# Moving quantiser units between the stages of a one-core cross-attention and FFN kernel, with the quantiser's steps in another order

## The chip, the core and the metric

The program runs on one core of a Trainium2 chip. It is one launch: a cross-attention layer with a router behind it, then a quantised matmul and a gated FFN whose three weight matrices are quantised to 16 levels and back on the chip. The metric is the device time of one execution in microseconds. The kernel before took 3158.2 us (median of 3 runs, 3157.79 to 3158.3).

## The reference, cut to what matters

```python
# x: (2, 512, 1024), ctx_4096: (2, 1024, 1024)
h = layernorm(x); x = x + attention(h, ctx, wq, wk, wv, wo)     # 32 query heads, 8 key/value heads of 128, rotary
h = layernorm(x); w_sum, w_dense = top8(softmax(h @ router_w.T + router_b))   # 64 experts
x = x + h * w_sum + w_dense @ expert_bias
x = x + fake_quant(layernorm(x)) @ fake_quant(ctx)       # round(v / s + z) clipped to 0..255, minus z, times s
w1, w2, w3 = nf4_quant_dequant(w1), nf4_quant_dequant(w2), nf4_quant_dequant(w3)
x = x + (silu(layernorm(x) @ w1.T) * (layernorm(x) @ w2.T)) @ w3.T     # hidden size 2752

def nf4_quant_dequant(w):                 # blocks of 64 numbers
    absmax = max(abs(block))
    idx = searchsorted(bounds, block / absmax)      # 15 bounds, 16 levels
    return NF4_CODE[idx] * absmax
```

## The kernel before, in words

All matrix products run in fp32 as three fp32r matmuls: each operand is split into a high part (a copy by ScalarE) and a low part (the difference, by VectorE or GpSimd), and `split_matmul` (L132 to L134) multiplies high by high, low by high and high by low. So almost every tile that TensorE reads needs a ScalarE copy and a subtraction before it.

There are three stages, each with its own loop per engine; engines meet only through semaphores, and each engine takes its instructions in the order in which they are written.

**Front.** 128 tiles of 24 matmuls (128x512) for K, V and Q. A key or query tile ("rotation tile") is copied out by ScalarE (`copy`, L608), turned by VectorE (`rotate`, L658, L659) and by GpSimd (L728, L731); a value tile (16 to 31 and 48 to 63) is only copied out. GpSimd also makes the low part of each head's weights (`low`, L714, tile `fr_wl`) one head ahead. The four PSUM banks of `fr_acc` go round, so TensorE can be up to four tiles ahead of the copies. Inputs are transposed on TensorE (L764) between tiles.

**Attention.** 256 steps of scores, softmax, transposes and value products.

**Tail.** A list of 392 slots. Slots 0 to 127 are `project` slots: one of 32 heads of the output projection for one of four sweeps, 12 matmuls each. A head's two inputs (256 KB each) go through a ring of four (`ring`); ScalarE copies the high part (`high`, L1634), and the low part is made by VectorE for odd heads (L1736) and by GpSimd for even ones (L1912). Between them, 16 context rows are scaled, clipped and rounded to codes (`scale_context`, `clip_context`, `round_context`), and from slot 64 and 128 on the `Chain` of each batch (layernorm, router, codes, quantised product, last layernorm) puts its pieces into later slots by number. Slots 128 to 391 are the FFN: `gate` slots (12 matmuls) and `down` slots (12 matmuls), with transposes of the weights between them.

**The quantiser (`Nf4`)** works through 65 units of 128x1024 weights. A unit is loaded; VectorE takes the block maxima (`max_vector`, L212 to L219); GpSimd divides (`norm_gpsimd`, L224); then come 7 steps in which ScalarE writes a ramp (Relu, L241) and VectorE clips and adds it (L262 for the first, L265 for the others); VectorE subtracts the sum from the input (L268), ScalarE takes the Sign of that (L245) and bends the sum in three Prelu folds (L250), VectorE puts both together (L271, L273), and GpSimd multiplies the maxima back (`finish_gpsimd`, L278). ScalarE issues 11 instructions for a unit, VectorE 13, GpSimd 2. Tiles are `fr_nf_*`, `at_nf_*`, `tl_nf`/`tl_above`/`tl_pt`/`tl_am` (slots 0 to 127) and `tl_two` (FFN).

`Spread` deals a stage's unit steps out over its slots by a weight per slot; an engine's loop over the slots issues what stands in the slot. Units before: 34 in the front, 12 in the attention, 8 in the tail's project slots, 11 in its FFN slots. `load_weight` in the FFN waits until the unit with its chunk has been stored (`landed`).

What leads each loop in the tail's first slot is written by hand: VectorE waits for the quantisation constants (`par_in`) and the router's inputs (`ro_in`) before it makes the low part of head 1:

```python
            dve.wait_ge(par_in, 64)
            dve.reciprocal(kq[:, 0:1], par[:, 0:1])
            ...
            dve.wait_ge(k_ready, 1)
            dve.wait_ge(ro_in, 48)
            low(1)
```

## Time and profile before

| | value |
|---|---|
| time, median of 3 runs | 3158.2 us (3157.79 to 3158.3) |
| time of the profiled execution | 3158.93 us |
| its span, first to last instruction | 3157.2 us |
| mean granted TensorE clock | 0.979 |
| TensorE matmuls busy | 2954.9 us (94%) |
| VectorE busy | 2311.9 us (73%) |
| ScalarE busy | 1919.0 us (61%) |
| GpSimd busy | 1094.0 us (35%) |

The span is 1.7 us shorter than the time of the same execution. Busy shares are means over stages that have different limits, so the stages have to be read apart; the front's matmuls run from 21 to 852 us, the attention's from 863 to 1813, the tail's project slots from 1825 to 2287, the FFN's from there to the end.

### The profile page before, as it was taken

How to read it: one execution, taken by the hardware profiler on the slowest of the kernel's cores; microseconds unless marked ns; L12 is line 12 of the kernel's file. 1: busy time of each engine (PE TensorE's matmuls, PEld its weight loads, DVE VectorE, ACT ScalarE, POOL GpSimd, SP SyncE). 2: the span in 40 equal slices, each digit the busy share in tenths (PEclk: the TensorE clock that was granted, in tenths of full speed). 3: DMA queues.
4: the chain of work that ended last, by engine and by line, in shares of the span. 5: the costliest groups of instructions: out<-in, count | busy, mean ns of one | idle time of the engine just before them, and what ended most of it. 6: DMA issues, size and time to landing. Idle time of an engine off the chain costs nothing. (4 is left out here: it accounts for less than half of the span.)

```text
span 3157.2 us, 39853 instructions
## 1 busy us (share of the span) xinstructions
PE 2954.9 (94%) x14326; PEld 2414.3 (76%) x14336; DVE 2311.9 (73%) x3394; ACT 1919.0 (61%) x2643; POOL 1094.0 (35%) x644
## 2 busy tenths in 40 slices
PE   7989899989799999999999978998999999999999
PEld 6767687767588888888888856776786788888887
DVE  5878788788588888888888748788456666666633
ACT  4676666666488888888888756655343344444411
POOL 4626428777623333333333246543300000000000
PEclk9999999999899999999999989999999999999999
DMA  5445344343332222222222187743421232222111
GB/s 181 143 151 169 120 136 134 114 137 127 125 109 83 79 94 84 78 94 81 88 101 73 55 301 261 242 166 132 169 67 61 85 96 87 74 72 67 60 37 57
DMA packets 231108, 362.18 MB, mean 115 GB/s; under 512 B 19456, under 2 KB 114688, under 8 KB 230912
## 3 DMA queue, kind: packets, MB, share of 16 engines
q1 hardware_dynamic: 230912, 359.63, 34.4%
q8 instruction: 115, 1.88, 0.2%
q14 instruction: 81, 0.66, 0.1%
HBM read 266.90 MB, written 92.67 MB: 114 GB/s over the span
## 5 line engine op out<-in xcount | busy, mean ns | idle before, releaser
L1108 DVE CUSTOM_DVE_ANT_0 at_sc<-at_s,at_mk 128x1024 f32<-128x1024 f32 x256 | 312.0, 1219 | 100.6 <-issue 98.2
L132 PE MATMUL fr_acc<-fr_xh,fr_wh 128*128 128x512 f32 x768 | 308.8, 402 | 57.6 <-POOL fr_wl L714 52.4
L241 ACT ACTIVATE fr_nf_above<-fr_nf_raw,sharp 128x1024 f32<-128x1024 f32 (+1 forms) x238 | 258.8, 1103 | 164.6 <-POOL fr_nf_raw L224 107.0
L1123 DVE TENSOR_TENSOR at_ptl<-at_t,at_pth 128x512 fp32r<-128x512 f32 x512 | 326.5, 679 | 30.6 <-ACT at_pth L1070 30.6
L1070 ACT ACTIVATE at_pth<-at_t 128x512 fp32r<-128x512 f32 x512 | 277.4, 595 | 112.0 <-PE at_t L1170 111.3
L1060 ACT ACTIVATE at_pr<-at_sc,at_low 128x1024 f32<-128x1024 f32 x256 | 295.7, 1155 | 36.0 <-DVE at_low L1108 30.6
L133 PE MATMUL fr_acc<-fr_xl,fr_wh 128*128 128x512 f32 x768 | 305.4, 398 | 0.0
L134 PE MATMUL fr_acc<-fr_xh,fr_wl 128*128 128x512 f32 x768 | 305.0, 397 | 0.0
L1170 PE MATMUL at_t<-ident,at_pr 128*128 128x128 f32 x2048 | 267.8, 273 | 12.2 <-DVE at_ptl L1123 11.2
L1170 PEld LDWEIGHTS at_t<-ident,at_pr 128*128 128x128 f32 x2048 | 236.3, 140 | 53.9 <-issue 19.3
L265 DVE SCALAR_TENSOR_TENSOR fr_nf_val<-fr_nf_above,fr_nf_val 128x1024 f32<-128x1024 f32 (+1 forms) x204 | 246.5, 1209 | 20.4 <-ACT fr_nf_above L241 3.2
L132 PE MATMUL tl_pa<-tl_ring_h 128*128 128x512 f32 x512 | 210.0, 410 | 40.9 <-POOL tl_ring_l L1912 16.1
L1912 POOL TENSOR_TENSOR tl_ring_l<-tl_ring,tl_ring_h 128x1024 fp32r<-128x1024 f32 x64 | 162.5, 2539 | 193.6 <-ACT tl_ring_h L1634 193.5
L132 PEld LDWEIGHTS fr_acc<-fr_xh,fr_wh 128*128 128x128 f32 x768 | 148.4, 193 | 99.3 <-issue 58.0
L132 PE MATMUL at_o<-at_pth,at_vh 128*128 128x512 f32 x512 | 221.9, 433 | 0.2 <-DVE at_ptl L1123 0.2
L132 PE MATMUL at_s<-at_kh,at_qh 128*128 128x512 f32 x512 | 201.8, 394 | 11.8 <-POOL at_ql L1004 11.8
L1652 ACT ACTIVATE tl_gu<-tl_pt 128x512 fp32r<-128x512 f32 x120 | 71.7, 597 | 226.5 <-PE tl_pt L2021 226.5
L1764 DVE TENSOR_TENSOR tl_gu<-tl_pt,tl_gu 128x512 fp32r<-128x512 f32 x120 | 82.6, 688 | 169.8 <-ACT tl_gu L1652 169.2
L133 PE MATMUL tl_pa<-tl_ring_l,tl_ring_h 128*128 128x512 f32 x512 | 203.9, 398 | 0.0
L134 PE MATMUL tl_pa<-tl_ring_h,tl_ring_l 128*128 128x512 f32 x512 | 203.6, 398 | 0.0
L134 PE MATMUL at_s<-at_kh,at_ql 128*128 128x512 f32 x512 | 201.9, 394 | 0.0
L134 PE MATMUL at_o<-at_pth,at_vl 128*128 128x512 f32 x512 | 201.1, 393 | 0.0
(224 smaller groups left out, 7842.6 us busy)
## 6 DMA issues: line engine op xcount, KB each, us to landing
tl_raw<-dq SPq DMA_DIRECT2D x87, 512.0 KB, 3.6
tl_ring<-o_d SPq DMA_DIRECT2D x128, 256.0 KB, 3.2
tl_ring<-in_L_xattn_wo SPq DMA_DIRECT2D x128, 256.0 KB, 3.9
fr_nf_raw<-in_L_ffn_w SPq DMA_DIRECT2D x33, 512.0 KB, 3.6
dq<-fr_nf_val SPq DMA_DIRECT2D x33, 512.0 KB, 3.6
fr_raw<-in_L_xattn_wq SPq DMA_DIRECT2D x32, 512.0 KB, 4.5
q_d<-fr_res SPq DMA_DIRECT2D x64, 256.0 KB, 2.3
rows<-q_d SPq DMA_DIRECT2D x64, 256.0 KB, 2.7
```

Source lines behind the costliest of these rows:

```text
L132: pe.matmul(out, w[0], x[0], start=start, stop=False)
L133: pe.matmul(out, w[0], x[1], start=False, stop=False)
L134: return pe.matmul(out, w[1], x[0], start=False, stop=stop)
L241: act.activation(self.ramps[j % 2][:, w], x, ACT.Relu, bias=self.sharp[:, j:j + 1], scale=SHARP).then_inc(self.above_done.sem, 1)
L265: dve.scalar_tensor_tensor(v, above, STEPS[j], v, ALU.min, ALU.add).then_inc(self.stepped.sem, 1)
L1060: act.activation(pr[:, n % 2], sc[:, n % 2], ACT.Exp, bias=low[:, n % 2:n % 2 + 1], scale=-1.0, accum_out=sums[:, h % 2, quarter:quarter + ...
L1070: act.activation(pt[0][:, h % 2, j * HALF:(j + 1) * HALF, (n % QT) * P:(n % QT + 1) * P], t_ps[:, j], ACT.Copy).then_inc(t_hi.sem, 1)
L1108: dve.tensor_tensor_reduce(sc[:, n % 2], s_ps[:, n % 2], mk[:, bb * QT + n % QT], -1.0, -NEG, ALU.add, ALU.min, low[:, n % 2:n % 2 + 1]).t ...
L1123: dve.tensor_tensor(pt[1][sl], t_ps[:, j], f32(pt[0][sl]), ALU.subtract).then_inc(t_lo.sem, 1)
L1170: last = pe.transpose(t_ps[:, j, c, :], pr[:, n % 2, k * P:(k + 1) * P], ident[:])
L1764: dve.tensor_tensor(lo, pt[:, no % 2], f32(hi), ALU.subtract).then_inc(w_lo, 1)
L1912: pool.tensor_tensor(ring_l[:, q % 4], ring[:, q % 4], f32(ring_h[:, q % 4]), ALU.subtract).then_inc(ring_lo_p, 1)
```

## The change

Six parts, which are made together.

1. **Units per stage**: 28 in the front (34 before), 12 in the attention, 6 in the project slots (8), 19 in the FFN slots (11).
2. **Order inside a unit**: the three folds stand straight after the seventh step and the Sign stands last, so a unit has 11 step numbers instead of 12. In the front and the tail VectorE takes each step one step after ScalarE (`late`); before, it took it in the same slot (front) or one slot later (tail). The next unit's maxima come after step 5 (before: after the subtraction, or one step later), the division one slot after that (attention: two). GpSimd finishes a unit before it divides the next.
3. **Context codes**: ScalarE adds the rounding constant, GpSimd clips, ScalarE subtracts and writes the codes. VectorE's rounding is gone. The 16 rows start at slot 5 instead of 3 and take four slots each instead of three.
4. **Loads at the start of the tail**: the four ring heads and one unit first; constants, second unit, context rows, X tiles and the router's inputs are spread over later slots. VectorE makes the constants at slot 4 and waits for the router's inputs at slot 62.
5. **Chain**: the codes' transposes, the product and the last layernorm stand one slot later.
6. **FFN weights of slots**: 1.0 for a gate slot and 0.3 for a down slot (before 1.0 for both).

```diff
-NS4 = NP4 + len(FOLDS) + 2
+NS4 = NP4 + len(FOLDS) + 1
...
-            f = j - NP4 - 2
-            if j < NP4:
+            f = j - NP4
+            if f < 0:
...
-            if f == 0:
+            elif f < len(FOLDS):
+                scale, _, slope = FOLDS[f]
+                if f:
+                    act.wait_ge(self.above_done.sem, n * NA4 + NP4 + f)
+                else:
+                    act.wait_ge(self.stepped.sem, n * ND4 + 2 * ND4 + NP4)
+                act.activation(fold, fold if f else self.val[:, s, w], ACT.Prelu, bias=self.sharp[:, NP4 + f:NP4 + f + 1],
+                               scale=scale, alpha=slope).then_inc(self.above_done.sem, 1)
+            else:
                 act.wait_ge(self.stepped.sem, n * ND4 + 2 * ND4 + NP4 + 1)
                 act.activation(x, x, ACT.Sign, bias=self.sharp[:, SIGNS:SIGNS + 1]).then_inc(self.above_done.sem, 1)
...
                 self.steps[q].append(divmod(k, NS4))
                 where[divmod(k, NS4)] = q
+                if k:
+                    self.late[q].append(divmod(k - 1, NS4))
...
-                self.norms[where[u - 1, ahead] + lag].append(u)
+                self.norms[where[u - 1, ahead] + norm_lag].append(u)
...
-                for u, j in plan.steps[q]:
+                for u, j in plan.late[q]:
                     nf.step_vector(dve, u, u % 2, [j], parts[u], units[u][2])
-                    if j == 8 and u + 1 < len(units):
+                    if j == AHEAD and u + 1 < len(units):
...
-                put("pe", z[t] + 2, "product", t, h)
-                put("dve", z[t] + 3, "product", t, h)
+                put("pe", z[t] + 3, "product", t, h)
+                put("dve", z[t] + 4, "product", t, h)
...
-            put("pe", z[t] + 1, "codes", t)
-            put("act", z[t] + 2, "codes", t)
+            put("pe", z[t] + 2, "codes", t)
+            put("act", z[t] + 3, "codes", t)
...
-            return 1.0
+            return 1.0 if s[0] == "gate" else 0.3
...
+            def round_context(n):
+                act.wait_ge(ones_made, 1)
+                act.wait_ge(ctx_scaled, n + 1)
+                act.activation(rows[:, n % 2], rows[:, n % 2], ACT.Identity, bias=rounding[:, 0:1]).then_inc(ctx_rounded, 1)
+
+            def code_context(n):
+                act.wait_ge(ctx_clipped, n + 1)
+                if n >= 2:
+                    act.wait_ge(ctx_out[n % 2], 16 * (n // 2))
+                act.activation(codes[:, n % 2], rows[:, n % 2], ACT.Identity, bias=rounding[:, 1:2]).then_inc(ctx_coded, 1)
...
-            dve.wait_ge(par_in, 64)
...
-            dve.wait_ge(ro_in, 48)
+            def constants():
+                dve.wait_ge(par_in, 64)
...
             low(1)
             for q in range(TOTAL + 2):
+                if q == CONTEXT_FROM - 1:
+                    constants()
+                if q == plan.BASE[0] - 2:
+                    dve.wait_ge(ro_in, 48)
...
-    chunks, late_units = 12, 8
+    chunks, late_units = 9, 6
```

Three places show what the change does to the order on an engine.

The first is ScalarE in the front, at the end of one unit in the first value tiles: L241 is a ramp, L245 the Sign, L250 a fold, L608 the copy of a tile. Before:

```order
L241 ACTIVATE fr_nf_above<-fr_nf_raw,sharp 128x1024 x3
L608 ACTIVATE fr_res<-fr_acc 128x512
L245 ACTIVATE fr_nf_raw<-fr_nf_raw,sharp 128x1024
L250 ACTIVATE fr_nf_above<-fr_nf_val,sharp 128x1024
L608 ACTIVATE fr_res<-fr_acc 128x512
L250 ACTIVATE fr_nf_above<-fr_nf_above,sharp 128x1024 x2
L241 ACTIVATE fr_nf_above<-fr_nf_raw,sharp 128x1024
```

The same place of the changed kernel, where the ramp is L242, the Sign L254 and the copy L614:

```order
L242 ACTIVATE fr_nf_above<-fr_nf_raw,sharp 128x1024 x2
L614 ACTIVATE fr_res<-fr_acc 128x512
L242 ACTIVATE fr_nf_above<-fr_nf_raw,sharp 128x1024
L250 ACTIVATE fr_nf_above<-fr_nf_val,sharp 128x1024
L250 ACTIVATE fr_nf_above<-fr_nf_above,sharp 128x1024
L614 ACTIVATE fr_res<-fr_acc 128x512
L250 ACTIVATE fr_nf_above<-fr_nf_above,sharp 128x1024
L254 ACTIVATE fr_nf_raw<-fr_nf_raw,sharp 128x1024
```

The folds no longer stand behind the Sign, which waits for VectorE's subtraction; the Sign is the unit's last ScalarE instruction.

The second is VectorE at the start of the tail: `tl_two` of 128x1 are the constants, `tl_ring_l` the low part of a head. Before:

```order
L1870 TENSOR_SCALAR tl_two<-tl_two 128x1
L1871 TENSOR_TENSOR tl_two<-tl_two 128x1
L1872 TENSOR_SCALAR tl_two<-tl_two 128x1
L1873 TENSOR_SCALAR tl_two<-tl_two 128x1
L1736 TENSOR_TENSOR tl_ring_l<-tl_ring,tl_ring_h 128x1024 x2
L212 TENSOR_REDUCE tl_am<-tl_nf 128x16
```

In the changed kernel:

```order
L1766 TENSOR_TENSOR tl_ring_l<-tl_ring,tl_ring_h 128x1024 x2
L213 TENSOR_REDUCE tl_am<-tl_nf 128x16
L218 SCALAR_TENSOR_TENSOR tl_am<-tl_am 128x16
L220 RECIPROCAL tl_am<-tl_am 128x16
L1766 TENSOR_TENSOR tl_ring_l<-tl_ring,tl_ring_h 128x1024
L1893 RECIPROCAL tl_two<-tl_two 128x1
```

The low parts of heads 1, 3 and 5 now stand ahead of the constants and of the wait for their load.

The third is ScalarE in the project slots with context rows: L1634 is the high part of a head, L1639 the scaling of a context row, L241 a ramp. Before:

```order
L1639 ACTIVATE tl_rows<-tl_rows,tl_two 128x1024
L241 ACTIVATE tl_pt<-tl_nf,sharp 128x1024
L1634 ACTIVATE tl_ring_h<-tl_ring 128x1024
L241 ACTIVATE tl_above<-tl_nf,sharp 128x1024
L1634 ACTIVATE tl_ring_h<-tl_ring 128x1024
L241 ACTIVATE tl_pt<-tl_nf,sharp 128x1024
L1634 ACTIVATE tl_ring_h<-tl_ring 128x1024
```

In the changed kernel, where these are L1649, L1654 and L242, and L1660 and L1666 are the two new pieces of the rounding:

```order
L1654 ACTIVATE tl_rows<-tl_rows,tl_two 128x1024
L1649 ACTIVATE tl_ring_h<-tl_ring 128x1024
L1660 ACTIVATE tl_rows<-tl_rows,tl_two 128x1024
L242 ACTIVATE tl_above<-tl_nf,sharp 128x1024
L1649 ACTIVATE tl_ring_h<-tl_ring 128x1024
L242 ACTIVATE tl_pt<-tl_nf,sharp 128x1024
L1649 ACTIVATE tl_ring_h<-tl_ring 128x1024
L1666 ACTIVATE tl_codes<-tl_rows,tl_two 128x1024
```

For each three heads ScalarE has two instructions more for the context row, and two ramps or folds instead of about three.

## Rows read from the trace of the kernel before

**Rows 1.** Stretches: us; busy PE, PEld, DVE, ACT, POOL (instructions); clock; DMA share; GB/s.

```profile
36.00:852.00 816.00, 733.75 (x3175) 596.43 (x3173) 649.89 (x704) 530.03 (x589) 505.43 (x307) 0.96 0.41 134
863.50:1812.90 949.40, 936.92 (x5120) 787.37 (x5120) 804.16 (x1564) 791.04 (x1313) 297.49 (x181) 1.00 0.26 87
1825.10:1849.60 24.50, 13.22 (x36) 10.20 (x37) 6.25 (x8) 5.37 (x5) 7.03 (x4) 0.63 0.81 238
1849.60:2007.00 157.40, 141.80 (x609) 113.40 (x608) 119.67 (x94) 109.72 (x107) 98.58 (x46) 0.98 0.83 293
2007.00:2151.00 144.00, 139.47 (x644) 107.84 (x646) 123.31 (x163) 88.64 (x102) 72.74 (x29) 1.00 0.52 177
2151.00:2287.00 136.00, 121.14 (x545) 93.22 (x547) 89.18 (x101) 60.65 (x65) 46.35 (x21) 0.94 0.45 155
2287.00:2500.00 213.00, 201.44 (x1032) 157.23 (x1037) 134.22 (x254) 74.28 (x119) 4.18 (x4) 0.98 0.21 65
2500.00:3005.00 505.00, 500.74 (x2398) 411.66 (x2397) 317.56 (x407) 220.91 (x283) 41.94 (x22) 1.00 0.25 77
3005.00:3157.00 152.00, 146.98 (x686) 121.10 (x684) 53.26 (x78) 20.11 (x35) 2.86 (x3) 1.00 0.14 47
```

**Rows 2.** PE's waits from 36 to 852 us: total us, times, longest.

```profile
PE fr_acc L132 <- POOL fr_wl L714: 47.8, 20, 7.3
PE fr_acc L764 <- DVE rows L670: 15.1, 1, 15.1
PE fr_acc L132 <- POOL fr_vl L720: 10.9, 1, 10.9
```

**Rows 3.** Division of units, L224: ns min/median/max, first and last start; who waited.

```profile
L224 POOL TENSOR_TENSOR fr_nf_raw<-fr_nf_raw,fr_nf_am x34: 1045/1907/1917, 37.0 to 822.0; 128x1024 f32<-128x1024 f32 x33, 128x512 f32<-128x512 f32 x1
...
  ACT fr_nf_above L241: 107.0, 25
```

**Rows 4.** Timeline of ACT, 158 to 186 us: start us, us, instruction, idle before.

```profile
164.57 2.16 ACT L241 ACTIVATE fr_nf_above<-fr_nf_raw,sharp 128x1024 f32<-128x1024 f32 x2 [2.27 <-POOL fr_nf_raw L224]
...
177.06 1.15 ACT L245 ACTIVATE fr_nf_raw<-fr_nf_raw,sharp 128x1024 f32<-128x1024 f32 x1 [2.60 <-DVE fr_nf_raw L268]
```

**Rows 5.** Timeline of DVE, the same stretch.

```profile
182.81 1.23 DVE L271 SCALAR_TENSOR_TENSOR fr_nf_above<-fr_nf_above,fr_nf_raw 128x1024 f32<-128x1024 f32 x1 [4.15 <-ACT fr_nf_above L250]
```

**Rows 6.** Timeline, 0 to 30 us: first and last of ten matmuls in sequence.

```profile
24.27 0.39 PE L133 MATMUL fr_acc<-fr_xl,fr_wh 128*128 128x512 f32 x1
...
26.31 0.39 PE L133 MATMUL fr_acc<-fr_xl,fr_wh 128*128 128x512 f32 x1
```

**Rows 7.** Timeline of all engines, 1805 to 1865 us, at head 1.

```profile
1840.28 2.36 DVE L1736 TENSOR_TENSOR tl_ring_l<-tl_ring,tl_ring_h 128x1024 fp32r<-128x1024 f32 x2 [14.96 <-DMA tl_two<-in_L_ffn_router_bias]
...
1841.56 0.79 PE L132 MATMUL tl_pa<-tl_ring_h 128*128 128x512 f32 x1 [11.27 <-DVE tl_ring_l L1736]
```

**Rows 8.** Timeline of ACT, 1948 to 1990 us.

```profile
1952.41 1.06 ACT L1634 ACTIVATE tl_ring_h<-tl_ring 128x1024 fp32r<-128x1024 f32 x1 [0.65 <-PE tl_pa L134]
1953.38 1.23 ACT L1639 ACTIVATE tl_rows<-tl_rows,tl_two 128x1024 f32<-128x1024 f32 x1
1954.51 1.14 ACT L241 ACTIVATE tl_above<-tl_nf,sharp 128x1024 f32<-128x1024 f32 x1
1955.55 1.04 ACT L1634 ACTIVATE tl_ring_h<-tl_ring 128x1024 fp32r<-128x1024 f32 x1
```

**Rows 9.** Groups by line: line, operation, count | busy us, mean ns | idle before.

```profile
L1751 DVE TENSOR_SCALAR tl_codes<-tl_rows 128x1024 bf16<-128x1024 f32 x16 | 27.0, 1686 | 6.7 <-POOL tl_rows L1916 6.7
L262 DVE TENSOR_SCALAR tl_nf<-tl_above 128x1024 f32<-128x1024 f32 x8 | 15.6, 1952 | 0.0
L262 DVE TENSOR_SCALAR tl_two<-tl_two 128x1024 f32<-128x1024 f32 x11 | 11.6, 1056 | 0.0
L1912 POOL TENSOR_TENSOR tl_ring_l<-tl_ring,tl_ring_h 128x1024 fp32r<-128x1024 f32 x64 | 162.5, 2539 | 193.6 <-ACT tl_ring_h L1634 193.5
```

**Rows 10.** PE's longest wait from 2151 to 2287 us: total us, times, longest.

```profile
PE tl_pc L2060 <- DVE tl_two L1846: 8.6, 3, 4.2
```

125 lines of the change are left out of this document (63 added, 62 removed).

## The prediction

> **What bounds the kernel now.** I read the stretches first, then TensorE's waits in the stretch with the most idle time, then the engines that it waits for.
>
> TensorE carries the kernel. At the full clock ten fp32r matmuls of 128x512 start within 2.04 us, from 24.27 to 26.31 [rows 6]: 2.04/9 = 0.227 us each. The stretches [rows 1] show where it stands still: 82.3 us from 36 to 852 (the front), 12.5 us in the attention, 11.3 us in the first 24.5 us of the tail, 15.6, 4.5 and 14.9 us in the rest of the project slots, 11.6, 4.3 and 5.0 us in the FFN. So the front holds more than half of what can be won, and the FFN from 2500 on nearly nothing.
>
> In the front the waits are for GpSimd's `fr_wl` (47.8 us in 20 pieces), for VectorE's normalised rows (15.1) and for `fr_vl` (10.9) [rows 2], 73.8 of the 82.3. None of these engines is full: VectorE is busy 650, ScalarE 530 and GpSimd 505 of 816 us [rows 1]. What they share is the quantiser's chain. Divisions start at 37.0 and 822.0 us, 34 of them [rows 3]: 785/33 = 23.8 us per unit. Within a unit the engines take turns: ScalarE waits 2.27 us for GpSimd's division and 2.60 us for VectorE's subtraction, then VectorE 4.15 us for the folds [rows 4, 5]; ScalarE waits 107.0 us in all for divisions [rows 3]. As queues are in order, a tile's copy stands behind these waits, GpSimd's rotation behind the copy, and the next head's `fr_wl` behind the rotation. So 34 units of 23.8 us are 809 us: the front is as long as its units, not as its matmuls.
>
> **The front's change.** Six units leave, and the chain of each gets shorter. The folds need the seventh step alone, so they run beside the subtraction: the 4.15 us wait loses the Sign and becomes about the Sign plus its hand-over, 1.2 us. The division is asked for six step numbers ahead of its first reader (before four), so the 2.27 us goes, and the subtraction is one to two slots old when the Sign reads it. Estimate: 23.8 - 2.3 - 2.6 - 3 = 16 to 19 us per unit, times 28 = 450 to 530 us, far below the 720 us of matmuls (3175 x 0.227). Units then no longer set the length; TensorE does. Of the 82.3 us I leave 10 (start-up waits of the first rows, first heads): 72 are won. Second, the clock: granted 0.96 here against 1.00 where there are no long waits [rows 1], and the busy time of 733.75 us is 13.0 above 3175 x 0.227 even if every one of the 3175 were a full-size matmul. Those 13 are restarts at the lower level after waits, and go with them. Front: -85; bounds -55 (two thirds of the waits go, half of the 13) and -95.
>
> In the attention the 12 units and their queue work stay. One fold now reads a sum that VectorE made in the same step; ScalarE is busy 791 of 949 us and TensorE 937 [rows 1]. I take 0, bounds -3 and +5.
>
> **The tail's start.** VectorE's first low part waits 14.96 us for the router's bias, and TensorE 11.27 us for it [rows 7]. The new order puts three low parts ahead of any such wait and sends the broadcast loads later. What comes next is the ring: heads 2 and 3 were issued ahead of the small loads' completion already, and the queue now holds one unit less. The wait also costs a restart: 36 matmuls are busy for 13.22 us where 8.2 would do, 5.0 us for two restarts (1825 and 1841.6) [rows 1], so 2.5 for this one. -14, bounds -9 and -14.
>
> **Project slots with context rows** (1849.6 to 2007, 157.4 us for 50 heads, whose matmuls need 600 x 0.227 = 136.2). VectorE loses 16 roundings, 27.0 us [rows 9]; ScalarE gets 32 instructions. Its starts are 0.97 apart after a head, 1.13 after a scaled row, 1.04 after a ramp [rows 8]. For three heads it needed 3 x 0.97 + 1.13 + 2.7 x 1.04 = 6.8 us and now 3 x 0.97 + 1.13 + 2 x 1.04 (the new pieces at a ramp's price; bounds 0.97 and 1.13) + 2.03 x 1.04 (66 unit steps instead of 96 over the slots) = 8.23 us, against 8.17 of TensorE. So here ScalarE comes level with TensorE. On top it waits in every second row for GpSimd's clip, which stands behind a `tl_ring_l` of 2.54 us [rows 9]: about 2 us each, 8 times, 16. 16 x 8.23 = 132 and the two remaining heads 5.4, plus 16: 153, against 157.4: -4. Bounds: -17 (no such wait) and +13 (all 16 rows wait).
>
> **Chain.** Codes' transposes wait 8.6 us in three pieces for VectorE's rounding [rows 10]; a slot more hides that behind a head's 12 matmuls, 2.7 us or more. With the clock at 0.94 in this stretch [rows 1] I add 2.5 of a restart. -11, bounds -4 and -14. The last layernorm moves one slot towards the first gate of the second half, which may wait 2 to 3 us; the codes of the second batch win about that from 2287 on: 0. From 2007 to 2151 (4.5 us idle) I change nothing.
>
> **The FFN** takes eight units more. VectorE without units: 53.26 of 152 us after 3005, 0.35 [rows 1]. From 2500 to 3005 that is 177 us, so 11 units took 317.6 - 177 = 141, 12.8 each. With 19: 177 + 243 = 420 of 505, 83%. ScalarE by the same working: 0.13 x 505 = 67, 14.0 per unit, 333 of 505. Cover shrinks: in gate slots VectorE has 1.67 steps of about 1.2 us, a product, a low part and a hidden low part can make 4 us against 2.7 of matmuls, and the lag must be gone by the down products, whose sums TensorE waits for two products later; down slots have 0.5 step instead of 0.83 for that. Idle was 4.3 us; I add 5, bounds 0 and +25.
>
> **A rule weighed.** The first step of a unit, a tensor_scalar, takes 1.95 us on average in the project slots, where GpSimd is often busy, and 1.06 in the FFN, where it hardly is [rows 9, 1]. The Trainium skill, page "SBUF — State Buffer", section "Who interferes with whom", says that VectorE instructions with two SBUF inputs contend with a GpSimd instruction that reads SBUF, and block fully; by that, 19 divisions and 19 finishes of 1.9 us could block VectorE for 72 us more in the FFN, 492 of 505, and the total would come out some 10 us higher. The 12.8 us per unit were measured with two such GpSimd instructions in each unit, so I keep 420.
>
> **Sum.** -85 + 0 - 14 - 4 - 11 + 0 + 5 = -109, from the profiled execution's 3158.9 (span 3157.2 and 1.7 around it): 3049.9. The median of the runs lies 0.7 below: **3049 us**. By the bounds alone -55 - 3 - 9 + 13 - 4 + 25 = -33 to -95 - 3 - 14 - 17 - 14 = -143; they don't all fall together.
>
> **Rivals.**
> - *ScalarE and VectorE give part back*: the context stretch waits in every row (+17 on my figure) and the FFN's lag reaches the down products (+20). For it: ScalarE level with TensorE, VectorE at 83%. Against: both have a mean below full, and a head's copy has a ring of four. 3086. Chance 0.17.
> - *GpSimd itself holds the front*: if `fr_wl` is late by GpSimd's own work, six units less take only 6/34 of 47.8, 8 us, with 11 + 15 of the other two waits and 5 of the clock: -39 instead of -85, 3095. For it: TensorE's waits carry GpSimd's name [rows 2]. Against: it is busy 505 of 816 us [rows 1]. Chance 0.09.
> - *The FFN's units come late* (the other side): 19 units in 505 us leave 26.6 us for each. A chain longer than that delays the stores which `load_weight` waits for, and each us costs 19. To be slower than now by 6 us it must eat 110 + 6: 26.6 + 6.1 = 32.7 us per unit gives 3165. For it: VectorE has other work for a third of the time in between. Against: 23.8 in the front, where it is busier and the chain longer. Chance 0.04.
> - *Nothing moves*: the later stages give back what the front wins, within 6 us; 3158. Chance 0.02.
> - My forecast, with 3028 to 3072 as its own range: chance 0.68.
>
> A measurement of this kernel tells changes of more than 0.2% (6 us). Faster 0.94, same 0.02, slower 0.04. The range reaches to the first two rivals: **3012 to 3095**.
>
> **What the profile after would show.** Front: stage end near 770 us, divisions some 26 us apart because the slots, not the chain, pace them, ScalarE's wait for divisions near 0, `fr_wl` waits under 10 us, clock 0.99. Tail: second head about 5 us after the first. Context slots: ScalarE over 90% busy, VectorE under 65%. FFN: VectorE 80 to 85%, GpSimd near 15%, TensorE idle under 15 us. Wrong would make it: `fr_wl` waits that stay, ScalarE waiting for clipped rows over 30 us, or weight tiles late for the last chunks.

## The result and the profile after

The changed kernel takes 3155.9 us (median of 20 executions, 3149.8 to 3162.3) against 3160.4 us for the kernel before (20 executions, 3157.8 to 3166.9). The ratio is 0.9984, interval 0.9977 to 0.9991: 0.1 to 0.2% less, where 3049 us had been predicted. Two large moves cancel. The stretches of the profiled execution show them. The columns are: from and to, length in us, busy time of TensorE's matmuls (PE), its weight loads (PEld), VectorE (DVE), ScalarE (ACT) and GpSimd (POOL), each with its instructions, then granted clock, DMA share and GB/s. The first five are whole stages: front, attention, heads 0 to 63, heads 64 to 127, FFN. Behind them stand the slots with context rows, the first stretch of the tail and the FFN's stretch with units.

```profile
36.00:752.40 716.40, 708.95 (x3176) 586.47 (x3174) 565.85 (x626) 458.95 (x522) 486.14 (x296) 1.00 0.44 143
763.40:1728.30 964.90, 940.01 (x5120) 787.97 (x5120) 811.76 (x1564) 792.35 (x1313) 302.89 (x181) 1.00 0.25 85
1740.50:1954.60 214.10, 192.06 (x793) 151.99 (x793) 113.67 (x96) 158.27 (x157) 120.26 (x55) 0.94 0.78 268
1954.60:2205.50 250.90, 228.63 (x1044) 175.59 (x1044) 180.63 (x230) 114.58 (x133) 94.88 (x40) 0.96 0.46 154
2205.80:3148.00 942.20, 871.04 (x4116) 701.65 (x4116) 618.78 (x842) 407.78 (x525) 89.24 (x45) 0.97 0.23 73
...
1765.00:1922.00 157.00, 136.84 (x561) 108.77 (x560) 78.77 (x63) 121.46 (x120) 88.67 (x43) 0.92 0.77 263
...
1740.50:1765.00 24.50, 24.49 (x100) 20.14 (x101) 13.79 (x15) 15.90 (x17) 15.58 (x7) 0.92 0.86 307
...
2400.00:2992.00 592.00, 535.05 (x2473) 434.08 (x2472) 443.30 (x528) 320.90 (x383) 82.23 (x38) 0.96 0.26 82
```

The same five stages before (cut at the same instructions, for the heads and the FFN inside the stretches of [rows 1]):

```profile
36.00:851.80 815.80, 733.75 (x3175) 596.43 (x3173) 649.89 (x704) 529.84 (x588) 505.23 (x307) 0.96 0.41 134
...
1825.10:2041.70 216.60, 189.05 (x792) 149.67 (x793) 152.78 (x127) 139.95 (x137) 129.19 (x58) 0.94 0.81 276
2041.70:2286.80 245.10, 226.57 (x1039) 174.99 (x1044) 185.43 (x237) 124.43 (x142) 95.50 (x42) 0.97 0.46 158
2287.10:3157.20 870.10, 849.15 (x4112) 689.97 (x4116) 504.95 (x738) 315.30 (x437) 48.99 (x29) 1.00 0.22 69
```

Length by length: the front wins 99.4 us, the attention loses 15.5 (949.4 in [rows 1]), the heads win 2.5 and lose 5.8, the FFN loses 72.1. With 0.7 us less between front and attention that is -9.2, as the spans have it: 3157.2 to 3148.0. Of the FFN's 72, 50 are idle time of TensorE (942.20 - 871.04 = 71.2, before 870.10 - 849.15 = 21.0). The other 22 are longer busy time of the same matmuls, at a granted clock of 0.97 instead of 1.00.

Who is waited for in the changed kernel, by stage (engine, tile and line that wait, <- whom they wait for: total us, times, longest): TensorE in the front, then ScalarE in the front, then TensorE in the attention and in the FFN.

```profile
PE fr_acc L133 <- POOL fr_vl L726: 3.8, 1, 3.8
PE fr_acc L770 <- DVE rows L676: 3.0, 2, 2.6
PE fr_acc L133 <- POOL fr_wl L720: 0.7, 1, 0.7
```
```profile
ACT fr_nf_above L250 <- DVE fr_nf_val L268: 106.6, 28, 6.1
...
ACT fr_nf_above L242 <- POOL fr_nf_raw L225: 6.0, 6, 3.5
```
```profile
PE at_t L1176 <- DVE at_ptl L1129: 24.1, 23, 2.4
```
```profile
PE tl_pa L133 <- DVE tl_X L1800: 46.2, 17, 6.6
PE tl_pt L2049 <- DVE tl_gu L1788: 11.0, 7, 3.1
```

Before, the FFN's longest wait in total was the same one for sums:

```profile
PE tl_pa L132 <- DVE tl_X L1776: 8.5, 9, 2.5
```

In the front, the waits of [rows 2] are gone (`fr_wl` 47.8 to 0.7). ScalarE's 107.0 us for divisions [rows 3] became 6.0, but 106.6 us now stand in the first fold (L250), once in each of 28 units: the wait was moved, not removed. In the FFN, TensorE waits for `add` (L1800), VectorE's sum of a down product into X. One such wait in the timeline (start us, length us, instruction, in brackets the idle time before it):

```profile
2733.00 5.21 DVE L268 SCALAR_TENSOR_TENSOR tl_two<-tl_two 128x1024 f32<-128x1024 f32 x4
...
2734.99 0.39 PE L135 MATMUL tl_pa<-tl_dn,tl_hT 128*128 128x512 f32 x1
...
2738.12 1.21 DVE L213 TENSOR_REDUCE tl_am<-tl_two 128x16 f32<-128x1024 f32 x1
2739.37 0.17 DVE L218 SCALAR_TENSOR_TENSOR tl_am<-tl_am 128x16 f32<-128x16 f32 x1
2739.58 0.25 DVE L220 RECIPROCAL tl_am<-tl_am 128x16 f32<-128x16 f32 x1
2739.75 1.22 DVE L1800 TENSOR_TENSOR tl_X<-tl_pa,tl_X 128x512 f32<-128x512 f32 x2
...
2740.43 0.79 PE L133 MATMUL tl_pa<-tl_dn,tl_hT 128*128 128x512 f32 x1 [5.06 <-DVE tl_X L1800]
...
2741.03 0.63 PE L134 MATMUL tl_pa<-tl_dn,tl_hT 128*128 128x512 f32 x1
...
2744.71 0.40 PE L134 MATMUL tl_pa<-tl_dn,tl_hT 128*128 128x512 f32 x1
```

The down product's two banks were full at 2735.4. VectorE had four unit sums in its queue and behind them the maximum of the next unit, 5.2 + 1.6 us in all, and only then come the two `add`s that free the banks. For 4 us behind the wait a matmul takes 0.63 us instead of 0.39. The stretches from 2740.4 and 2744.4 (columns as above) give the granted clock for it, 0.50 and then 0.99, the lower (1.2 GHz) and the upper (2.4 GHz) of its two levels:

```profile
2740.40:2744.40 4.00, 3.97 (x9) 3.14 (x10) 3.19 (x3) 1.44 (x2) 1.42 (x1) 0.50 0.00 0
2744.40:2750.00 5.60, 5.60 (x26) 4.59 (x25) 3.28 (x5) 2.02 (x2) 0.00 (x0) 0.99 0.00 0
```

### The profile page after: what moved, and what is told of

It reads as the page before. It is cut to its first block and busy times, and to the rows that moved or that the text cites. A ratio compares the mean times of both kernels' runs of the same rounds, so it can differ in the third digit from the quotient of the medians.

```text
span 3148.0 us, 39900 instructions
## 1 busy us (share of the span) xinstructions
PE 2960.1 (94%) x14336; PEld 2419.4 (77%) x14336; DVE 2304.7 (73%) x3378; ACT 1950.3 (62%) x2675; POOL 1109.6 (35%) x646
## 5 line engine op out<-in xcount | busy, mean ns | idle before, releaser
L1114 DVE CUSTOM_DVE_ANT_0 at_sc<-at_s,at_mk 128x1024 f32<-128x1024 f32 x256 | 312.0, 1219 | 106.9 <-issue 105.7
L133 PE MATMUL fr_acc<-fr_xh,fr_wh 128*128 128x512 f32 x768 | 299.9, 391 | 7.0 <-POOL fr_wl L720 5.4
L242 ACT ACTIVATE fr_nf_above<-fr_nf_raw,sharp 128x1024 f32<-128x1024 f32 (+1 forms) x196 | 215.8, 1102 | 113.0 <-DVE fr_nf_val L268 52.4
L242 ACT ACTIVATE tl_two<-tl_two,sharp 128x1024 f32<-128x1024 f32 x133 | 152.7, 1148 | 103.2 <-DVE tl_two L268 56.8
L268 DVE SCALAR_TENSOR_TENSOR fr_nf_val<-fr_nf_above,fr_nf_val 128x1024 f32<-128x1024 f32 (+1 forms) x168 | 201.3, 1198 | 13.7 <-ACT fr_nf_above L242 3.0
L1766 DVE TENSOR_TENSOR tl_ring_l<-tl_ring,tl_ring_h 128x1024 fp32r<-128x1024 f32 x64 | 95.6, 1493 | 154.1 <-ACT tl_ring_h L1649 154.1
L134 PE MATMUL at_o<-at_ptl,at_vh 128*128 128x512 f32 x512 | 200.8, 392 | 0.0
```

The costliest lines, as they stand in the source:

```text
L133: pe.matmul(out, w[0], x[0], start=start, stop=False)
L134: pe.matmul(out, w[0], x[1], start=False, stop=False)
L242: act.activation(self.ramps[j % 2][:, w], x, ACT.Relu, bias=self.sharp[:, j:j + 1], scale=SHARP).then_inc(self.above_done.sem, 1)
L268: dve.scalar_tensor_tensor(v, above, STEPS[j], v, ALU.min, ALU.add).then_inc(self.stepped.sem, 1)
L1114: dve.tensor_tensor_reduce(sc[:, n % 2], s_ps[:, n % 2], mk[:, bb * QT + n % QT], -1.0, -NEG, ALU.add, ALU.min, low[:, n % 2:n % 2 + 1]).t ...
L1766: dve.tensor_tensor(ring_l[:, q % 4], ring[:, q % 4], f32(ring_h[:, q % 4]), ALU.subtract).then_inc(ring_lo_d, 1)
```

## The experiments

Lengths of the stages in the profiled execution of each run, from the first matmul of a stage to its last (heads 64 to 127 to the FFN's first matmul, the FFN to the end of the span), and the median of the runs. Runs e11, e12 and e15 to e17 leave out part of the computation; they only tell what an engine's load is worth. The front here begins at 6.4 us.

```
run (units front/attention/project/FFN)        front  attn.  h 0-63  h 64-127   FFN   median
before                  34/12/8/11             845.4  949.4  216.6   245.4    870.0   3160.4
changed                 28/12/6/19             746.0  964.9  214.1   251.3    942.1   3155.9
e1  old division        34/12/8/11             844.3  965.5  235.3   258.4    871.6   3210.8
e2  FFN even            28/12/6/19             747.8  967.2  216.7   253.4    915.2   3132.5
e3  FFN empty step      28/12/6/19             748.3  965.1  214.1   253.7    951.2   3164.8
e4  attention empty step                       747.1  966.0  214.8   253.4    938.6   3157.1
e5  before, new division only                  740.9  947.8  204.1   238.0    938.1   3099.8
e6  maximum with step 8                        786.0  953.6  208.7   250.8    918.3   3149.7
e7  e1 + front empty step                      830.6  968.3  236.6   258.6    871.7   3197.0
e8  30/12/6/17                                 771.9  965.2  214.9   257.3    912.0   3151.7
e9  context and chain back                     748.1  967.5  203.1   249.9    938.3   3138.9
e10 attention and FFN mended                   751.4  949.6  214.7   255.8    901.5   3102.5
e11 FFN, lighter VectorE                       751.3  965.9  214.0   257.4    925.2   3145.6
e12 FFN, lighter ScalarE                       748.4  967.9  214.4   258.1    928.5   3144.4
e13 best of each stage                         740.7  948.6  193.6   239.4    901.9   3054.3
e14 e13 + sums earlier                         738.6  950.1  195.4   238.1    888.8   3041.3
e15 e1 + front, lighter VectorE                825.0  968.0  235.4   259.0    871.5   3189.8
e16 e1 + front, lighter ScalarE                813.6  966.3  234.8   258.5    871.7   3177.9
e17 e1 + front, lighter GpSimd                 839.2  963.5  234.8   258.4    871.8   3199.4
e18 changed + sums earlier                     749.4  968.3  213.8   251.9    937.0   3151.0
```

A stage that an edit does not touch shows how far one profile can be trusted. In runs that share its code and its units, the front is 746.0 to 751.4, the attention 963.5 to 968.3, heads 64 to 127 are 251.3 to 258.1, the FFN is 938.3 to 942.1 with 19 units and 871.5 to 871.8 with 11.

### Which part moves the time: the division or the order (e1, e5, e8)

**e1**, the changed kernel with the old division:

```diff
-    chunks, late_units = 9, 6
+    chunks, late_units = 12, 8
```

> The old division of the units (34 front, 12 attention, 8 project slots, 11 FFN) under all the rest of the change. Theory 1 (VectorE's load in the gate slots: 1.67 steps in each of them make it late, and the down products' sums stand behind the steps): with 11 units a gate slot gets 0.96 steps, and the FFN from its first gate to the end goes from 944 us back to 870 to 880. Theory 2 (the first fold needs VectorE's sum of the same step, so ScalarE stands still once in every unit until VectorE has ended its slot): 11 of 19 stalls stay, 944 goes to about 912. In the front, 34 units of the shorter chain: if a unit needs under 21 us the front still ends near 752; if 24, near 850. Total near 3080 by theory 1 and a front that holds, near 3115 by theory 2, near 3165 if the front falls back.

The ratio to the kernel before is 1.0164 (1.0149 to 1.0179). The FFN is back at 871.6, but the front at 844.3, as before. At 3210.8 the total is above all three figures expected, as the attention (965.5), heads 0 to 63 (235.3) and heads 64 to 127 (258.4) are longer than before: with the old division, the rest of the change costs 50 us. ScalarE's waits in the front, and its divisions:

```profile
ACT fr_nf_above L250 <- DVE fr_nf_val L268: 122.8, 34, 5.6
...
ACT fr_nf_above L242 <- POOL fr_nf_raw L225: 21.2, 13, 4.2
```
```profile
L225 POOL TENSOR_TENSOR fr_nf_raw<-fr_nf_raw,fr_nf_am x34: 1039/1905/2893, 38.1 to 817.9; 128x1024 f32<-128x1024 f32 x33, 128x512 f32<-128x512 f32 x1
```

Divisions from 38.1 to 817.9 us: 23.6 us per unit, against 23.8 before [rows 3]. The new order of the steps brings the units 0.2 us closer. `Spread` deals the units out over all tiles, so in either kernel this spacing is the front's length over the number of units; it does not measure a unit's own chain, and the prediction read it as if it did. Theory 2 falls: with 11 units the FFN loses 2 us, as theory 1 had it, and not 42.

**e5**, the other half, in the kernel before and nothing else:

```diff
-    chunks, late_units = 12, 8
+    chunks, late_units = 9, 6
```

> The kernel before with nothing but the division of the units changed, 34/12/8/11 to 28/12/6/19. Theory 3 (what the front wins and the FFN loses comes from where the units lie, and the new order of the steps gives nothing): front ends near 752 (851.8 before), attention stays at 949 (the 15 us that it loses come from the new order), FFN from 870 to 910 to 945, total 3105 to 3135. Rival (the shorter chain of a unit wins the front, as the prediction has it): 28 units of 23.8 us end the front near 710 to 720 us of units, but the waits for divisions stay, front end at 770 to 790, total above 3140.

The ratio to the kernel before is 0.9809 (0.9795 to 0.9824): the division alone is 1.8% faster than the whole change. Its front and its FFN (same columns as above):

```profile
36.00:747.20 711.20, 708.07 (x3176) 586.09 (x3176) 572.12 (x627) 460.33 (x522) 483.16 (x296) 1.00 0.46 146
...
2160.30:3098.40 938.10, 872.14 (x4112) 701.51 (x4116) 606.73 (x842) 409.35 (x525) 83.30 (x45) 0.97 0.23 73
```

So the division makes both the front's gain (845.4 to 740.9) and the FFN's loss (870.0 to 938.1). All else in the change costs 50 us on top in the profiled spans (3098.4 to 3148.0): 5 in the front, 17 in the attention, 10 and 13 in the heads, 4 in the FFN. Theory 3 holds by stage; its total came 5 us below the range. In the front ScalarE still waits 53.1 us for divisions here, against 6.0 in the changed kernel, and this front is the shorter one by 5 us: the waits that the new order removed were not on the way.

**e8**, two units back from the FFN:

```diff
-    chunks, late_units = 9, 6
+    chunks, late_units = 10, 6
```

> Two units go back from the FFN to the front: 30/12/6/17. From the first experiment six units in the front cost 98 us and eight in the FFN 71 us. If the costs are proportional: front 746 to 779, FFN 942 to 924, total 3170. If both are steep near full load (theory of the queues): the front stays under 760 and the FFN falls to 905 to 915, total 3125 to 3140.

The front gets 26 us longer with two units more (as the first of the two expectations had it) and the FFN 30 us shorter (as the second had it). The total, 3151.7, is 4 us below the changed kernel. The FFN's price is steep near the end: from 11 to 17 units 6.7 us each (871.6 to 912.0), from 17 to 19 units 15 each.

### The FFN (e2, e3, e11, e12, e18)

**e2**

```diff
-            return 1.0 if s[0] == "gate" else 0.3
+            return 1.0
```

> FFN steps spread evenly: weight 1.0 in the down slots too, so 1.31 steps in every slot instead of 1.67 in gate slots and 0.5 in down slots; 19 units stay. Theory 1: TensorE's waits for the sums (46 us) fall under 20, the FFN (944 us) to 890 to 905, total near 3105. Theory 2: the stalls are once per unit wherever the steps lie, FFN within 15 us of 944, total 3140 to 3165.

The FFN takes 915.2, 27 us less; the waits for the sums are 37.5 us in 23 pieces instead of 46.2 in 17. The weights cost a third of the loss; theory 1 is right in sign and too large in size. With the same weights and units but the old order of the steps the FFN takes 938.1 (e5): in this stage the new order gains 23 us, and the new weights cost 27.

**e3**: twelve step numbers instead of eleven, the seventh without work on ScalarE.

```diff
-            f = j - NP4
+            f = j - NP4 - self.gap
```

> FFN units alone get an empty step between the last ramp and the first fold, so that the fold reads a sum that VectorE made a step earlier; 12 step numbers per unit instead of 11, the same instructions. Theory 2: ScalarE's wait in its folds (74.5 us from 2400 to 2992) falls under 20, the FFN (944 us) to 880 to 900, total near 3100. Theory 1: the folds' waits go, but VectorE's load in the gate slots is the same, FFN 930 to 950, total 3135 to 3160.

The FFN takes 951.2, no better; ScalarE's wait in the folds only fell from 74.5 to 67.2 us, in 15 units instead of 19. As some 1.8 step numbers stand in a gate slot here, an empty step is not always an empty slot, so this test against theory 2 is a weak one; the strong one is e1.

**e11 and e12** take work from one engine and leave all waits:

```diff
+                    part = slice(0, 64 if self.light and j in (2, 4) else width)
-                    dve.scalar_tensor_tensor(v, above, STEPS[j], v, ALU.min, ALU.add)
+                    dve.scalar_tensor_tensor(v[:, part], above[:, part], STEPS[j], v[:, part], ALU.min, ALU.add)
```

> Leaves out part of the computation: in the FFN's 19 units VectorE makes two of its seven sums over 64 of 1024 columns; all waits and all of ScalarE's work stay. That takes about 2 us of 13 per unit from VectorE, 40 us in all. If VectorE's load is what the FFN pays for (443 us of work where the matmuls would take some 505), the stage falls from 942 to 880 to 900. If the turns that ScalarE and VectorE take set it, it stays above 920.

> Leaves out part of the computation: in the FFN's 19 units ScalarE makes the second and third fold over 64 of 1024 columns, about 1.8 us per unit, 34 us in all; VectorE keeps its work. If VectorE's load sets the stage, it stays at 930 to 942; if ScalarE's queue or the turns set it, it falls to 885 to 915.

The FFN takes 925.2 and 928.5: 38 us less of VectorE's work (618.8 to 581.1) buy 17, and 29 us less of ScalarE's (407.8 to 378.6) buy 14. The second lies in neither of its two ranges. Neither engine's load holds the stage by itself. That a unit's steps pass from one to the other, and so both count, fits these numbers but was not shown apart.

**e18**, in the changed kernel, one of VectorE's two sums per down slot ahead of the unit's steps:

```diff
-                for p, k in plan.sums(q - 1):
+                for p, k in plan.sums(q - 1)[1:]:
                     add(p, k)
...
+                for p, k in plan.sums(q)[:1]:
+                    add(p, k)
                 for u, j in of2(spread2.late, q):
```

> The changed kernel, with nothing but the first of a down slot's two sums added in that slot ahead of the unit's steps. If the steps that stand ahead of the sums are what the FFN waits for, it falls from 942 to 915 to 930, as much as the 13 us between the two runs before or more, since there are more waits for sums here (46.2 us); if lag comes from elsewhere, it stays within 8 us of 942.

The FFN takes 937.0, one us below the range of unedited runs, and TensorE's waits for sums are 37.7 us instead of 46.2: little is won. That VectorE comes late to the down slots here already would explain it; no run tried it.

### The attention and the maximum (e4, e6, e10)

**e4** is e3's edit in the attention.

```diff
-        plan = Spread(len(units), [n >= UNITS_FROM for n in range(ALL - 4)], lag=2, sync_lag=6, norm_lag=2)
+        nf.gap = 1
+        plan = Spread(len(units), [n >= UNITS_FROM for n in range(ALL - 4)], lag=2, sync_lag=6, norm_lag=2, gap=1)
```

> The same empty step in the attention's 12 units alone. The attention (763.6 to 1728.3, 964.7 us, 949.4 before) has nine pieces of 1.5 to 2.5 us idle which before did not show. If the first fold's wait for a sum of the same step makes them, the stage goes back to 950, total 12 to 15 us less than 3156. Rival: the block maximum, taken three step numbers earlier, lands between VectorE's low parts: the stage stays at 960 to 966, total within 4 us of 3156.

The attention takes 966.0: nothing is won. The stalls in the timeline show the other theory's picture, a maximum (L213 to L220) between a unit's sum (L268) and the scores (L1114), and TensorE waiting for the low part behind them:

```profile
1224.08 2.20 DVE L268 SCALAR_TENSOR_TENSOR at_nf_val<-at_nf_above,at_nf_val 128x1024 f32<-128x1024 f32 x1
...
1226.20 1.21 DVE L213 TENSOR_REDUCE at_nf_am<-at_nf_raw 128x16 f32<-128x1024 f32 x1
...
1227.83 1.22 DVE L1114 CUSTOM_DVE_ANT_0 at_sc<-at_s,at_mk 128x1024 f32<-128x1024 f32 x1
...
1230.11 1.16 PE L1176 MATMUL at_t<-ident,at_pr 128*128 128x128 f32 x8 [2.36 <-DVE at_ptl L1129]
```

The sum ahead of the maximum is also 0.98 us longer than usual (the last section says why), so the picture alone does not part the two; the next run does.

**e6**

```diff
-AHEAD = 5
+AHEAD = 8
```

> The block maximum of the next unit is taken with step 8, where VectorE has no other work for the unit, and not with step 5, where it also makes a sum; nothing else changes. Theory: in the attention a slot's VectorE work is two of 1.22, four of 0.68 and a step of 1.22, 6.4 us of about 7.5; 1.65 us more in one slot does not fit, so the nine stalls are the maxima, and the stage goes from 965 back to 950 to 953; in the FFN the queue ahead of the sums gets shorter by 1.65 us once per unit, 942 to 915 to 930; total 3115 to 3130. Rival: the maximum is not it, and a later division makes ScalarE wait for it as before (107 us in the front then): attention 963 to 967, front 746 to 760, total 3150 to 3170.

Both came, in different stages: attention 953.6 (-11), FFN 918.3 (-24), first heads -5, and the front 786.0 (+40, more than the rival had). In the front ScalarE waits 121.2 us for divisions here, against 6.0 in the changed kernel. So the early maximum serves the front, where the division is then ready when the next unit begins, and costs time in the attention and the FFN, where it stands in a slot with VectorE's own work.

**e10** has e2's weights and the maximum with step 8 (`LATE`) in the attention and the FFN alone, and e4's empty step in the attention.

```diff
-                    if j == AHEAD and u + 1 < len(units):
+                    if j == LATE and u + 1 < len(units):
...
-                    if j == AHEAD and u + 1 < len(f_units):
+                    if j == LATE and u + 1 < len(f_units):
```

> Two stages are changed, each read by itself. Attention: maximum with step 8 and an empty step ahead of the folds. The maximum alone gave 953.6 and the empty step alone nothing (966.0); if the fold's wait in the same step is the rest, 947 to 950; if not, 953 to 955. FFN: maximum with step 8 and weight 1.0 in the down slots. Each alone gave 918.3 and 915.2 from 942.1; if they act on different stalls, 888 to 900; if both only ease the same queue ahead of the sums, 910 to 918. Total 3085 to 3100 by the first of each.

The attention takes 949.6 and the FFN 901.5. The attention is whole again (TensorE's `at_t` waits are 11.4 us in 12 pieces; with the maximum alone 13.5 in 15). The two FFN edits together win 41 of the 72 us, where 27 and 24 singly would make 51.

### The project slots (e9)

VectorE rounds the context rows again in one instruction, and the chain has its old slots.

```diff
-                    if q == context_slot(n) + 1:
-                        round_context(n)
-                    if q == context_slot(n) + 3:
-                        code_context(n)
...
+                dve.tensor_scalar(codes[:, n % 2], rows[:, n % 2], ROUND, ROUND + QMID, ALU.add, ALU.subtract).then_inc(ctx_coded, 1)
...
-        r, z, y = [6 + 3 * t for t in range(QT)], [27 + 3 * t for t in range(QT)], [44 + t for t in range(QT)]
+        r, z, y = [6 + 3 * t for t in range(QT)], [27 + 3 * t for t in range(QT)], [43 + t for t in range(QT)]
```

> In the changed kernel two parts are undone that lie in separate halves of the project slots: the context rows are rounded by VectorE again (first 64 heads), and the chain has its old slots (second 64 heads). First half, 214.1 us now, 204.1 with the old code and the same units: if ScalarE's two more instructions per row and its waits for clipped rows (17.5 us) cost it, it goes to 196 to 205, the start's gain of 11 us included; if the new order of the steps costs it, it stays at 210 to 216. Second half, 251.3 now, 238.0 with the old code: 244 or less if the new slots cost it, 248 to 254 if not. Total 3132 to 3145 by the first of each.

Heads 0 to 63 take 203.1, so ScalarE's part in the context rows cost 11 us. The wait that goes with it is in the changed kernel's list for ScalarE from 1765 to 1922 us, and not in e9's:

```profile
ACT tl_codes L1666 <- POOL tl_rows L1942: 17.5, 7, 3.9
```

Heads 64 to 127 take 249.9, not told apart from 251.3 to 258.1: a gain or loss by the chain's new slots does not show.

### The front with 34 units (e7, e15 to e17)

**e7** is e3's edit in the front, with e1's division (`nf.gap = 1`, `chunks, late_units = 12, 8`).

> The old division (as in the first experiment, front 844.3 us) with an empty step ahead of the first fold in the front's units alone, which takes away ScalarE's wait in the folds (122.8 us, 34 pieces). Theory A (the turns that the engines take within a unit set the front's length): 34 units lose 2 to 3 us each, front 745 to 780, total 3110 to 3150. Theory B (the load per slot sets it: 34 units of steps beside rotations and low parts, VectorE busy 649 of the 716 us that the matmuls would take): front stays at 835 to 850, total 3200 to 3215.

The front takes 830.6, 14 us less than e1 and between the ranges of the two theories, and ScalarE still waits 111.1 us in 34 folds (122.8 before the edit). With 34 units of 12 step numbers over some 125 tiles there are about three steps to a slot, so an empty step mostly lies in the same slot. The edit did not do what it was for, and decides nothing.

**e15, e16 and e17** take work from one engine of the front with 34 units: VectorE as in e11, ScalarE as in e12, GpSimd dividing and finishing one block of 64 columns:

```diff
+        width = BLK if self.light else width
         raw = self.blocks(self.raw[:, s], width)
```

> Leaves out part of the computation: 34 units in the front as in the first experiment (844.3 us), VectorE making two of its seven sums per unit over 64 columns, about 68 us less work, all waits kept. If VectorE's load (649 us beside 722 of matmuls) holds the front, it falls to 770 to 800. If the turns within a unit hold it, a unit gets 2 us shorter at each of two turns at most where they are on the chain: 800 to 820. If GpSimd holds it, 835 to 845.

> Leaves out part of the computation: 34 units in the front, ScalarE making the second and third fold over 64 columns, about 60 us less work. If VectorE's load holds the front, it stays above 830. If the chain of turns within a unit holds it, the folds are part of it: 785 to 815. If GpSimd holds it, 835 to 845.

> Leaves out part of the computation: 34 units in the front as in the first experiment (844.3 us), GpSimd dividing and finishing 64 of 1024 columns of each unit, about 130 us less of its work. Lighter VectorE gave 825.0 and lighter ScalarE 813.6. If GpSimd's queue (its low parts and rotations behind a unit's two long instructions) holds the front, it falls to 750 to 780; if the three engines' turns share it, to 790 to 815; if GpSimd has nothing to do with it, it stays above 835.

The front's rows, from 36 us to its end:

```profile
36.00:831.90 795.90, 731.49 (x3176) 593.60 (x3176) 586.18 (x706) 528.29 (x589) 506.43 (x307) 0.97 0.42 138
```
```profile
36.00:820.20 784.20, 729.79 (x3176) 593.71 (x3176) 650.33 (x706) 478.20 (x589) 505.19 (x306) 0.97 0.43 140
```
```profile
36.00:845.40 809.40, 734.51 (x3176) 595.40 (x3176) 637.47 (x706) 530.43 (x588) 399.90 (x308) 0.97 0.42 135
```

Against e1 (648.97, 530.84 and 505.20 us busy, front 844.3), 63 us less of VectorE's work make the front 19 us shorter, 53 us less of ScalarE's 31, and 105 us less of GpSimd's 5, which is within what one profile tells. TensorE waits for GpSimd's `fr_wl` by name (36.3 us in e1), and still 34.9 us in e17: GpSimd's own work for the units does not hold the front. No single engine's load does; the turns that VectorE and ScalarE take fit best, but what limits 34 units in full stays open.

### The version that beats both (e13, e14)

**e13** is e5 with the new start of the project slots, and in the FFN the new order, weight 1.0 and the maximum with step 8.

```diff
-        nf2 = Nf4(
+        nf2 = Nf4Late(
...
-                for u, j in of2(spread2.steps, q - 1):
+                for u, j in of2(spread2.late, q):
                     nf2.step_vector(dve, u, u % 2, [j], parts2[u])
-                    if j == NP4 and u + 1 < len(f_units):
+                    if j == 8 and u + 1 < len(f_units):
```

`Nf4Late` is the quantiser with the changed kernel's order of steps.

> Each stage takes the version that did best in it: front, attention and project slots with the old order of the steps and VectorE's rounding (740.9, 947.8, 204.1 and 238.0 with the new division), the new start of the project slots (11 us less), the FFN with the new order, weight 1.0 and the maximum with step 8 (901.5). If the stages are independent, they add up to 6.3 + 740.9 + 11 + 947.8 + 12.2 + 193 + 238 + 0.3 + 901.5 = 3051, range 3040 to 3065. If the FFN's gain came from another stage's timing, it stays at 930 and the total at 3080 or more.

The median is 3054.3, the ratio 0.9655 (0.9637 to 0.9673); all stages are as they were by themselves. The new start alone takes heads 0 to 63 from 204.1 (e5) to 193.6.

**e14** adds e18's edit.

> As the run above, but VectorE adds the first of a down slot's two sums in that slot, ahead of the unit's steps, and not a slot later behind them. Theory (the two banks of the down products leave VectorE no slot of slack, so any lag of its steps stands ahead of a sum): TensorE's waits for sums (30.6 us) fall under 15 and the FFN to 875 to 890. Theory of the load: VectorE's work is the same, the lag moves elsewhere, 895 to 910.

The median is 3041.3, the ratio 0.9619 (0.9605 to 0.9633). TensorE's waits for sums, e13 and then e14:

```profile
PE tl_pa L133 <- DVE tl_X L1873: 29.5, 21, 3.3
```
```profile
PE tl_pa L133 <- DVE tl_X L1873: 21.7, 26, 2.5
```

The FFN goes from 901.9 to 888.8. VectorE does the same work in both (618.4 and 618.1 us, and 618.8 in the changed kernel), so the place ahead of the steps is what counts. Why the same edit did so little in e18 was not shown.

## Why the prediction was wrong, point by point

**The step that failed** is the FFN's term: "Idle was 4.3 us; I add 5, bounds 0 and +25". The stage measured +72. By stage, the measured moves differ from the forecast's terms by -14 in the front, +16 in the attention, +16 in heads 0 to 63, +17 in heads 64 to 127 and +67 in the FFN, so this term is two thirds of the miss. VectorE's work in it was well estimated: 505.0 + 8 x 12.8 = 607 us for the whole stage, measured 618.8. The share came out as expected too: the stretch with units holds 2473 matmuls where the one before held 2398, which at the old pace take 521 us, and VectorE's 443.3 us are 85% of that, 83% predicted. The error is to take a mean load below full as room: "the lag must be gone by the down products" was named and then priced at 5 us. At 19 units TensorE waits 46.2 us for sums that stand behind a unit's steps (8.5 before), and its clock falls to 0.97. With the same 618 us of VectorE's work the stage takes 942 us in the changed kernel and 889 in e14. The runs settle 41 of the 72: the weights of the down slots (27) and the maximum in a slot with a sum (24), which overlap by 10. Another 13 go in e14. The remaining 17 over 871.6 stay open; in the changed kernel fewer units shorten the stage (e1, e8), and lighter work of one engine gives only a part (e11, e12).

**The front.** -85 was predicted, with -95 as its bound, and -99 came: nearly right in size, with the wrong reason. The "16 to 19 us per unit" from a shorter chain would have let 34 units end early; with 34 units the front stayed at 844.3 (e1). The waits for divisions and for the Sign did go, but the first fold took their place, and with the old order, where a part of them stays, the front is as short (e5). It is the six units less that make the gain: 28 units, 25.3 us apart ((719.3 - 37.2) / 27, first and last division), fit beside 716 us of matmuls. A sum of waits along a unit was taken for its length, as if nothing else would end last when they went. Against the rival *GpSimd itself holds the front* stand e17 and the size of the gain, 60 us over that rival's -39.

**Attention**: 0, bounds -3 and +5, against +15.5. The work is nearly the same (VectorE 812 us, before 804), but the prediction overlooked that the maximum moved from a step without work on VectorE to one with a sum, in a stage where VectorE is 85% busy [rows 1]. e6 shows 11 us for that. e10 shows 4 more for the fold's sum of the same step, which the prediction did name; unedited runs differ by as much.

**The tail's start**: -14, bounds -9 and -14. TensorE is busy in all of the first 24.5 us, with 100 matmuls instead of 36 [rows 1]: 64 more, at 0.227 us each 14.5 us. This term was right. e13 against e5, which differ by this part in the project slots, gives -10.5; e5 already had 60 matmuls in these 24.5 us, with its start unedited, and no run tried why.

**Context rows**: -4, bounds -17 and +13. Heads 0 to 63 are 2.5 us shorter in all, so behind a start some 14 us shorter they are about 12 longer: within the bounds, not near the figure. (Without any wait the prediction's own sum gives 137 us and so a bound of -20, not -17.) Its mechanism, ScalarE waiting for clipped rows, came as priced, 17.5 us against 16, and what ScalarE took over costs 11 (e9). But ScalarE was busy 121.46 of 157 us, 77%, not over 90. What was missed is that the new order of the steps costs here too: 203.1 (e9) against 193.6 (e13) with the same start and the same rounding.

**Chain**: -11 against no difference that shows (e9). Codes' 8.6 us [rows 10] went, and others came, 7.4 us of them in one wait for normalised rows. Heads 64 to 127 take some 10 to 13 us longer in the new order than in the old (249.9 and 251.3 in e9 and the changed kernel, 238.0 and 239.4 in e5 and e13); what in the order does that was not tried.

**The rivals.** *Nothing moves*, with 0.02, is what happened, and in the FFN through the first rival's mechanism at more than three times its price (lag that reaches the down products: +20 on the forecast's figure there, +67 here). *FFN's units come late* looked at the right stage, but not the place: TensorE's own waits are for sums, and no wait for a load stands in its list for the FFN. Of the listed signs, front, divisions, `fr_wl` waits, clock and the second head came. TensorE's idle time in the FFN, "under 15 us", was 57 from 2400 to 2992, and VectorE was busy 75% of it. None of the three signs that were to show the forecast wrong appeared, although it was wrong: none of them looked at the sums. The bounds added to -33 on the slow side with the attention's -3; with its +5 they make -25. The measured -9 lies outside both.

## What to carry to other kernels

Work that is moved between stages is to be priced by what the queue of the receiving engine holds ahead of the instruction that TensorE waits for, not by that engine's mean busy share. In this kernel VectorE at 79% of the front's length left TensorE 7.5 us idle there, and at 85% of the matmuls' time it cost 8% in the FFN, of which a better place for the same work gave back three quarters. A wait that disappears from a list is a gain only if the stage gets shorter; here a test with the old number of units showed that it did not. A change of several parts is best timed stage by stage: the parts that cancel hid a 1.9% gain (e5), and read by stage they led to a version 3.8% faster (e14).

## What the runs showed of the hardware

A unit's sum on VectorE kept its length before and spread in the changed FFN (ns min/median/max of line L265 before, L268 after):

```profile
L265 DVE SCALAR_TENSOR_TENSOR tl_two<-tl_two x66: 1212/1216/1228, 2518.2 to 2979.1; 128x1024 f32<-128x1024 f32 x66
```
```profile
L268 DVE SCALAR_TENSOR_TENSOR tl_two<-tl_two x114: 1160/1218/2603, 2433.0 to 2978.1; 128x1024 f32<-128x1024 f32 x114
```

The mean went from 1217 to 1288 ns, 8 us over 114 sums, a part of the 11 us that VectorE's work was over its estimate. The timeline shows when a sum is long. Here the sum began 0.16 us ahead of a division on GpSimd; it kept its length, and the division took 2.75 us where its median is 1.91:

```profile
2445.03 1.16 DVE L268 SCALAR_TENSOR_TENSOR tl_two<-tl_two 128x1024 f32<-128x1024 f32 x1
2445.19 2.75 POOL L225 TENSOR_TENSOR tl_two<-tl_two,tl_am 128x1024 f32<-128x1024 f32 x1 [21.54 <-DVE tl_am L220]
```

Here the division began 0.38 us ahead; it kept its length, and the sum took 2.60 us and ended 1.08 us after the division:

```profile
2479.19 1.90 POOL L225 TENSOR_TENSOR tl_two<-tl_two,tl_am 128x1024 f32<-128x1024 f32 x1 [21.48 <-DVE tl_am L220]
2479.57 2.60 DVE L268 SCALAR_TENSOR_TENSOR tl_two<-tl_two 128x1024 f32<-128x1024 f32 x1
```

In the attention's timeline above, the sum at 1224.08 took 2.20 us, 0.98 more than the usual 1.22, while GpSimd ran an instruction until 1225.20 (same timeline):

```profile
1222.80 2.40 POOL L1007 TENSOR_TENSOR at_vl<-rows,at_vh 128x1024 fp32r<-128x1024 f32 x1
```

The Trainium skill, page "SBUF — State Buffer", section "Who interferes with whom", says that a VectorE instruction with two SBUF inputs contends with a GpSimd instruction that reads SBUF. These rows agree with it: of the two, the one that began second took about as much longer as the first still had to run. But only 21 of the 114 sums overlap a GpSimd instruction at all, and 9 of them had to wait, so the price was 8 us in the sums, not the 72 that the prediction weighed. The reason that it gave for leaving them out, that the 12.8 us per unit had been measured with two such instructions in each unit, does not hold for the sums: before, none of the FFN's 66 overlapped one.
